# Ranks within a group as sums of signs on ScalarE, and 14 node groups moved from the message sweep to the third edge sweep

### Which function is being tuned?

```python
edge_index = jnp.stack([src, dst])
x = _layernorm(x + _L0_gnn_ref(x, edge_index, edge_attr_128, ...), axis=-1)   # messages, two-layer update, inner norm
x = _layernorm(x + _L1_gnn_ref(x, edge_index, ...), axis=-1)                  # two mean aggregations (SAGE)
x = _layernorm(x + _L2_gnn_ref(x, edge_index, edge_weight, ...), axis=-1)     # two weighted aggregations (GCN)
x = _layernorm(x + _L3_gnn_ref(x, edge_index, ...), axis=-1)                  # batch norm, attention, softmax over edges of one src
...
# in L3: segment sums over src, so the kernel sorts the edges by src
emax = jax.ops.segment_max(e, src, num_segments=N)
denom = jax.ops.segment_sum(ee, src, num_segments=N)
out = jax.ops.segment_sum(attn[:, None] * mapped[dst], src, num_segments=N)
```

### What does the change do?

The count of earlier equal digits in a group is no longer made by itself. Each edge gets a key, digit x 512 + position in the group; ScalarE takes the sign of (own key - 0.5 - key of each of the 512 edges) and sums it, for each of 4 columns. Half of that sum, plus 256, is the number of smaller keys in the group. The bin starts are corrected for it: the group's own edges of lower bins are subtracted (`before`/`ones` matmuls on the histogram), and the 256 is added. The keys are float32 rows that are broadcast to 128 partitions by DMA, beside the float16 digits that are still loaded for the lookup.

Node groups: 36 instead of 50 in the message sweep, 50 instead of 36 in the third edge sweep, where the edge stream has 5 slots instead of 6 and the dense stream 5 instead of 4. In the message sweep the addition of `ln_b` to the gathered rows moves from GpSimd to VectorE. Several lists of estimated times change.

```diff
-        digit = [dram(f"digit{n}", [EP]) for n in range(2)]
+        key_row = [dram(f"key_row{n}", [EP]) for n in range(2)]
+        own_key = [dram(f"own_key{n}", [EP]) for n in range(2)]
...
-        earlier = sb("earlier", [P, J, GR], BF16)
+        in_group = sb("in_group", [EG, GR])
...
# once for each of the two passes of the sort
+                link(dve, nc.vector.scalar_tensor_tensor(out=key[:], in0=low_f[:], scalar=float(GR), in1=in_group[:],
+                                                         op0=ALU.mult, op1=ALU.add))
+                nc.vector.tensor_scalar(low_f[:], key[:], -0.5, None, ALU.add)
...
# bin_bases
-                    link(dve, nc.vector.memset(lower[:], 0.0))
+                    link(dve, nc.vector.memset(lower[:], GR / 2 / P))
...
-                        link(dve, nc.vector.tensor_scalar(first[:, c, :], first[:, c, :], spare[:, c:c + 1], None, ALU.add))
+                        link(dve, nc.vector.scalar_tensor_tensor(out=first[:, c, :], in0=first[:, c, :], scalar=spare[:, c:c + 1],
+                                                                 in1=spare[:, P + c * EG:P + (c + 1) * EG],
+                                                                 op0=ALU.add, op1=ALU.subtract))
...
+                    for c in range(chunks):
+                        for other in range(c + 1):
+                            ins = nc.tensor.matmul(spare[:, P + c * EG:P + (c + 1) * EG], (before if other == c else ones)[:],
+                                                   hist[:, other, :], start=(other == 0), stop=(other == c))
+                    ins.then_inc(bases_ready, 1)
...
# rank_stream
-                sp.dma_start(dig_col[b][:], dram_vec(digit[n], row)).then_inc(LD.sem[b], 16)
+                sp.dma_start(key[b][:], key_row[n][bass.ds(row, GR)].partition_broadcast(P)).then_inc(LD.sem[b], 16)
+                sp.dma_start(own[b][:], dram_vec(own_key[n], row)).then_inc(LD.sem[b], 16)
...
-                elif step.startswith("inner"):
-
-                    j = int(step[-1])
-                    if j:
-                        dve.wait_ge(*DV.done(f"inner{j - 1}", k, b))
-                    nc.vector.scalar_tensor_tensor(out=same[b][:], in0=dig[b][:], scalar=dig_col[b][:, j:j + 1],
-                                                   in1=earlier[:, j, :], op0=ALU.is_equal, op1=ALU.mult,
-                                                   accum_out=inner[b][:, j:j + 1]).then_inc(DV.sem[b], 1)
...
-                    dve.wait_ge(*DV.done(f"inner{J - 1}", k, b))
-                    nc.vector.tensor_tensor(above[b][:], bank[:, 0:2 * J:2], inner[b][:], ALU.add).then_inc(DV.sem[b], 1)
+                    dve.wait_ge(*AC.done(f"under{J - 1}", k, b))
+                    nc.vector.scalar_tensor_tensor(out=above[b][:], in0=under[b][:], scalar=0.5, in1=bank[:, 0:2 * J:2],
+                                                   op0=ALU.mult, op1=ALU.add).then_inc(DV.sem[b], 1)
...
+            def act_part(act, step, k, b):
+
+                j = int(step[-1])
+                if j:
+                    act.wait_ge(*AC.done(f"under{j - 1}", k, b))
+                else:
+                    act.wait_ge(*LD.all(k, b))
+                nc.scalar.activation(signs[b][:], key[b][:], ACT.Sign, bias=own[b][:, j:j + 1], scale=-1.0,
+                                     accum_out=under[b][:, j:j + 1]).then_inc(AC.sem[b], 1)
...
# message_stream
-                elif step == "xb":
-                    pool.wait_ge(*GA.all(k, b))
-                    nc.gpsimd.tensor_tensor(xb[b][:], tr[b][:], ln_b[:], ALU.add).then_inc(PO.sem[b], 1)
...
+                elif step == "xb":
+                    dve.wait_ge(*PE.done("tT", k, b))
+                    dve.wait_ge(*DV.done("z0", k, b))
+                    ins = nc.vector.tensor_tensor(tr[b][:], tr[b][:], ln_b[:], ALU.add)
                 elif step == "ln0_x":
                     dve.wait_ge(*DV.done("ln0_w", k, b))
-                    dve.wait_ge(*PO.done("xb", k, b))
-                    ins = nc.vector.tensor_tensor(z[b][:], z[b][:], xb[b][:], ALU.add)
+                    ins = nc.vector.tensor_tensor(z[b][:], z[b][:], tr[b][:], ALU.add)
...
-        dense_shares = (50, 36, 27, 47, DG - 160)
+        dense_shares = (36, 36, 27, 47, DG - 146)
...
# third edge sweep
-            sweep(timed(edge_stream(part, lanes[0:6], ring, 3), 0,
+            sweep(timed(edge_stream(part, lanes[0:5], ring, 3), 0,
...
-                  timed(dense_stream(part, lanes[6:10], ring, dense_from[4], dense_shares[4]), 0.496,
+                  timed(dense_stream(part, lanes[5:10], ring, dense_from[4], dense_shares[4]), 0.87,
```

More of the change, by code:

```diff
@@ L35 @@
 class Lane:
-    KINDS = ("pe_done", "act_done", "dve_done", "pool_done", "loaded", "listed", "gathered", "scattered", "stored")
+    KINDS = ("pe_done", "act_done", "dve_done", "loaded", "listed", "gathered", "scattered", "stored")
     NODE_KINDS = ("pe_done", "act_done", "dve_done", "loaded", "listed", "scattered", "stored")
@@ L49, in kinds @@
         return Lane.NODE_KINDS if n < 10 else Lane.INDEX_KINDS
-    INDEX_KINDS = ("pe_done", "dve_done", "loaded", "listed", "gathered", "scattered", "stored")
+    INDEX_KINDS = ("pe_done", "act_done", "dve_done", "loaded", "listed", "gathered", "scattered", "stored")
     def __init__(self, sem, n, kinds):
@@ L386, in _ @@
                 nc.gpsimd.memset(ones[:], 1.0).then_inc(const_ready, 1)
-                nc.gpsimd.memset(earlier[:], 1.0).then_inc(const_ready, 1)
+                pool.iota(in_group[:], pattern=[[1, GR]], base=0, channel_multiplier=0,
+                          allow_small_or_imprecise_dtypes=True).then_inc(const_ready, 1)
                 nc.gpsimd.memset(last_group_keep[:], 1.0).then_inc(const_ready, 1)
@@ L412, in _ @@
                     nc.vector.memset(t[:], 0.0)
-                dve.wait_ge(const_ready, 9)
+                dve.wait_ge(const_ready, 8)
                 dve.wait_ge(weights_in, weights_total)
@@ L486, in build @@
             low_i = tile("low_i", I32)
-            low_f = tile("low_f")
+            low_f, key = tile("low_f"), tile("key")
             low_h = tile("low_h", F16)
@@ L508, in _ @@
                 sp.dma_start(block_view(sorted_dst_row), int_total[:]).then_inc(vectors_written, 16)
-                sp.dma_start(block_view(digit[0]), low_f[:]).then_inc(vectors_written, 16)
+                sp.dma_start(block_view(key_row[0]), key[:]).then_inc(vectors_written, 16)
+                sp.dma_start(block_view(own_key[0]), low_f[:]).then_inc(vectors_written, 16)
                 sp.dma_start(block_view(digit_row[0]), low_h[:]).then_inc(vectors_written, 16)
-                sp.wait_ge(vectors_written, 13 * 16)
+                sp.wait_ge(vectors_written, 14 * 16)
             @block.gpsimd
@@ L876, in _ @@
                     nc.tensor.matmul(spare[:, 0:chunks], before[:], totals[:], start=True, stop=False)
-                    nc.tensor.matmul(spare[:, 0:chunks], ones[:], lower[:], start=False, stop=True)\
-                      .then_inc(bases_ready, 1)
+                    nc.tensor.matmul(spare[:, 0:chunks], ones[:], lower[:], start=False, stop=True)
+                    for c in range(chunks):
[3 more added lines that the diff above has]
+                    ins.then_inc(bases_ready, 1)
         def rank_stream(part, lanes, n, chunks, bank):
@@ L884, in rank_stream @@
             hot, = tiles(part, f"rank{n}", slots, "hot", shape=(chunks, GR), dt=BF16)
-            same, = tiles(part, f"rank{n}", slots, "same", dt=BF16)
-            dig_col, inner, above = tiles(part, f"rank{n}", slots, "dig_col", "inner", "above", shape=(J,))
+            signs, = tiles(part, f"rank{n}", slots, "signs", dt=BF16)
+            key, = tiles(part, f"rank{n}", slots, "key")
+            own, under, above = tiles(part, f"rank{n}", slots, "own", "under", "above", shape=(J,))
             rank, = tiles(part, f"rank{n}", slots, "rank", shape=(J,), dt=I32)
             rec, = tiles(part, f"rank{n}", slots, "rec", shape=(J * 4,), dt=I32)
-            LD = Steps(lanes, "loaded", ["digits", "columns", "records"], 16)
-            DV = Steps(lanes, "dve_done", [f"hot{c}" for c in range(chunks)] + [f"inner{j}" for j in range(J)] + ["above", "rank"])
+            LD = Steps(lanes, "loaded", ["digits", "keys", "own", "records"], 16)
+            AC = Steps(lanes, "act_done", [f"under{j}" for j in range(J)])
+            DV = Steps(lanes, "dve_done", [f"hot{c}" for c in range(chunks)] + ["above", "rank"])
             PE = Steps(lanes, "pe_done", ["lookup"])
@@ L947, in rank_stream @@
             chain = [("sp", "load", 4)] + [("dve", f"hot{c}", 0.55) for c in range(chunks)]
-            chain += [("dve", f"inner{j}", 0.81) for j in range(J)]
+            chain += [("act", f"under{j}", 0.8) for j in range(J)]
             chain += [("pe", "lookup", 1.5), ("dve", "above", .3), ("dve", "rank", .3), ("pool", "scatter", 10)]
```

(86 more changed lines are left out.)

9 lines of the change are left out of this document (3 added, 6 removed).

### Where does the old version spend its time?

The page is one execution under the profiler, slowest core; times in us unless marked ns, Lnnn a source line. Parts: engine busy times, 40 slices in busy tenths (PEclk is TensorE's granted clock), DMA queues, the critical chain, the costliest instruction groups (busy, mean ns, idle before and its releaser), DMA issues. The chain is left out here.

```text
span 5253.9 us, 72046 instructions
## 1 busy us (share of the span) xinstructions
PE 4369.0 (83%) x14426; PEld 2244.0 (43%) x14426; DVE 3922.5 (75%) x8552; ACT 3121.6 (59%) x6420; POOL 3171.7 (60%) x2996
## 2 busy tenths in 40 slices
PE   3999979999995999958888688884999995776665
PEld 1444434444442444424443344432555553444443
DVE  4888858888886988957777899994777773555554
ACT  2777746666663666637777455552777773444443
POOL 3766645555552766643332566653777776777776
PEclk9999989999997999979999899997999997767766
DMA  3777854455543766647886677744655552222221
GB/s 75 167 162 167 169 114 101 99 103 103 102 93 82 156 152 150 140 93 190 205 206 153 153 174 176 170 105 104 162 160 157 157 158 77 53 55 54 55 54 42
DMA packets 1548381, 663.39 MB, mean 126 GB/s; under 512 B 1276482, under 2 KB 1367633, under 8 KB 1547950
## 3 DMA queue, kind: packets, MB, share of 16 engines
q1 hardware_dynamic: 1454302, 524.51, 44.0%
q0 software_dynamic: 93824, 136.24, 10.6%
HBM read 430.83 MB, written 235.44 MB: 127 GB/s over the span
## 5 line engine op out<-in xcount | busy, mean ns | idle before, releaser
L608 POOL DMA_INDIRECT edge_sr<-table,edge_s_idx x784 | 800.1, 1021 | 733.1 <-DMA edge_s_idx<-src_row 456.1
L636 PE MATMUL bank<-dense__hT,ones 128*128 128x512 f32 x1568 | 800.6, 604 | 32.7 <-ACT dense__hT L1195 31.5
L1198 ACT ACTIVATE dense__inv<-bank,eps 128x512 f32<-128x512 f32 x784 | 537.3, 686 | 291.9 <-PE bank L636 291.0
L1195 ACT ACTIVATE dense__hT<-dense__z 128x512 f32<-128x512 f32 x784 | 490.4, 625 | 274.9 <-DVE dense__z L1225 272.1
L613 POOL DMA_INDIRECT record<-rank_rec,rank_rank x392 | 434.8, 1109 | 343.5 <-DVE rank_rank L926 238.1
L1225 DVE SCALAR_TENSOR_TENSOR dense__z<-bank,centred_col,dense__xc 128x512 f32<-128x512 f32 x588 | 435.1, 741 | 261.7 <-PE bank L636 255.8
L636 PE MATMUL bank<-dense__xT,w_upd_x 128*128 128x512 f32 x392 | 220.3, 645 | 266.1 <-DVE dense__xT L1214 250.0
L636 PEld LDWEIGHTS bank<-dense__hT,ones 128*128 128x128 f32 x1568 | 279.4, 193 | 331.5 <-issue 255.9
L608 POOL DMA_INDIRECT msg_tr<-in_x_dram,msg_t_idx x196 | 186.7, 953 | 362.2 <-DMA msg_t_idx<-dst_gather_idx 261.8
L1192 ACT ACTIVATE dense__hT<-bank,c_sage_b 128x512 f32<-128x512 f32 x196 | 134.6, 687 | 352.5 <-PE bank L636 352.4
L608 POOL DMA_INDIRECT chain_xr<-in_x_dram,chain_idx x196 | 195.7, 998 | 159.0 <-DMA chain_idx<-src_gather_idx 110.0
(11 more groups left out here) (338 smaller groups left out, 11765.0 us busy)
## 6 DMA issues: line engine op xcount, KB each, us to landing
dense__xr<-in_x_dram SPq DMA_DIRECT2D x784, 64.0 KB
edge_tr<-table SPq DMA_DIRECT2D x196, 256.0 KB
edge_scale<-edge_rows SPq DMA_DIRECT2D x196, 256.0 KB
out_dram<-dense__xr SPq DMA_DIRECT2D x592, 64.0 KB
table<-chain_h SPq DMA_DIRECT2D x98, 256.0 KB
dense__free<-free_rows SPq DMA_DIRECT2D x196, 128.0 KB
edge_mask<-same_rows SPq DMA_DIRECT2D x196, 128.0 KB
table<-edge_tr SPq DMA_DIRECT2D x98, 256.0 KB
```

Of the source, the lines that this page charges most:

```text
L608: pool.indirect_dma_start(out=rows_out, out_offset=None, in_=source, in_offset=bass.IndirectOffsetOnAxis(ap=idx[:, j:j + 1], axis=0)).then ...
L636: ins = nc.tensor.matmul(target[:], weight[:], xT[:], start=(n == 0), stop=(n == len(terms) - 1))
L1195: ins = nc.scalar.activation(hT[b][:], z[b][:], ACT.Square)
L1198: ins = nc.scalar.activation(inv[b][:], bank[:], ACT.Abs_reciprocal_sqrt, bias=eps[:], scale=1.0 / D)
```

### How fast was the old version?

| | |
|---|---|
| time, median of 3 runs | 5258.61 us (5251.96 to 5265.66) |
| profiled execution, its own time | 5255.62 us |
| its span | 5253.9 us |
| TensorE (PE) busy | 4369.0 us, 83% |
| VectorE (DVE) busy | 3922.5 us, 75% |
| ScalarE (ACT) busy | 3121.6 us, 59% |
| GpSimd (POOL) busy | 3171.7 us, 60% |
| mean granted TensorE clock | 0.916 |

### Faster or slower?

Change in run time: -1.6%.

The change makes the kernel faster: 5176.38 us (median of 4 runs, 5164.9 to 5177.26) against 5256.07 us of the kernel before in the same runs, a ratio of 0.984 (0.982 to 0.986), or 80 us. The forecast was 5190 us.

A forecast was written before the change was run, and what follows sets the result against it. TensorE was taken to bound the message sweep, and the third edge sweep after the change, with ScalarE close behind. Terms -125 + 70 - 20 + 5 = -70 us gave 5190 us, range 5125 to 5255; faster 0.78.

The forecast's parts named there:

- Message sweep, forecast -125 us: Message sweep: TensorE bounds it; fourteen node groups fewer take 140 us off, 15 us given back at the end: -125 us.
- Third edge sweep, forecast +70 us: Third edge sweep: the bound moves to TensorE, 676 us at 96% plus 25 us of start is 730 us: +70.
- Slower by the third sweep keeping TensorE at 81%: Third edge sweep: ScalarE and larger DMA load hold TensorE's share; sweep 835 us, +175, kernel 5315 us; slower 0.12.
- First edge sweep, forecast -20 us: First edge sweep: VectorE falls to 410 us from 555 while TensorE's 581 stays: -20 us.
- The rest, forecast +5 us: Larger key loads and small matmuls add 5 us.
- The sign pass: Third edge sweep: ScalarE gains 196 sign passes at about 0.63 + 0.19 us, 160 us in all.
- the 76 of the forecast: Message sweep: VectorE loses 110 us of passes and gains 34 us for GpSimd's addition, from 784 to 708 us.

### Why was the prediction right, and where its sizes were off?

**The main cause.** The message sweep was bound by TensorE, and 14 node groups fewer took 149 us of TensorE's work and 134 us of time out of it. The third edge sweep took those groups for 40 us, although they brought 125 us of TensorE's work with them. It could do so for two reasons, and the whole gain needs both: the signs took the count off VectorE, which had been full there, and a fifth node slot let groups be loaded every 13.7 us instead of 17.3 (589.6 us over 43 loads, and 537.5 over 31). Every engine takes one group of every slot in an iteration, and an iteration takes 69 us before and after; it now carries five node groups instead of four. With the signs alone the kernel took 5257 us against 5256, no gain at all. With the move and the fifth slot alone, and the count still on VectorE, it took 5237 us, and an iteration of the third sweep 73 us. With signs and move but four node slots and six edge slots in that sweep, and its old lists, it took 5320 us, worse than before. The new lists do not do it by themselves: with them, the signs and four node slots, but without the move, it took 5302 us. All together: 5176.

**Message sweep, forecast -125 us, measured -134.** The prediction held that TensorE bounds it and that 14 groups are worth 140 us of TensorE, and gave back 15 us for the end of the sweep, where message groups run with no node groups beside them. TensorE lost 149 us and the stage 134, so 15 us are indeed given back: TensorE's idle time in the sweep grew from 52 us to 67. Most of it lies at the end: until 1200 us TensorE is busy 490 of 498 us, after that 256 of 315.

```profile
702.00:1200.00 498.00, 490.33 (x1387) 235.75 (x1388) 420.53 (x1112) 345.68 (x625) 236.60 (x236) 0.99 0.51 107
1200.00:1515.00 315.00, 255.81 (x752) 121.93 (x751) 262.50 (x799) 165.87 (x308) 155.96 (x156) 0.95 0.42 95
```

**Third edge sweep, forecast +70 us, measured +40.** This is the term that was mis-sized. The direction was right: the bound moves from VectorE to TensorE. The size was wrong in two places. The sweep before was read as 660 us where the marks give 673, and a node group was priced at 10 us of TensorE where this sweep pays 9.0 (125.5 us over 14; the message sweep 10.7), so that TensorE's work came to 662 us and not 676. The idle time was as forecast: 51 us (713 less 662) against 54. One more trace has the same code in this sweep (only the `ln_b` addition of the message sweep is back on GpSimd), and there it took 720.6 us, so the +40 is known to some 8 us.

**What the prediction did not see.** It took full VectorE to be the only thing that held the third sweep. The slots held it at the same pace: 4 slots with a turn of 69 us are a group every 17.3 us, and with the signs alone that pace stayed (17.4) though VectorE was down to 81%. What keeps an iteration at 69 us with no engine full, the chain of a slot's steps or their order, is not shown. The added slot was in the diff, and the sum gave it no weight; it came out right only because the change has the slot in it, and that is luck. The first theory after the result made the same mistake, and priced the signs alone at a gain of about 90 us; they gave none.

**Slower by the third sweep keeping TensorE at 81%.** The prediction gave this as its strongest way to slower, with ScalarE and the DMA load as the reason, and 5315 us. It did not come to pass: TensorE is at 93% there (662 of 713 us). With four node slots instead of five it did: TensorE was busy 718 of 877 us, 82%, and the kernel took 5320 us. So the price was near (it had the sweep at 835 us) and the reason was another: the share hung on the slots.

**First edge sweep, forecast -20 us, measured -19.** VectorE's work fell from 564 us to 439 and TensorE's stayed (583 and 582), so that only TensorE's idle time could shrink, from 97 us to 80. Not all of it comes from the signs: with the new lists and the count still on VectorE the sweep took 673 us, 7 less than before.

**The rest, forecast +5 us, measured +22.** Start, second and fourth edge sweep and attention became 4 to 8 us longer each in the traces. The fourth sweep differs in its lists of times alone, and took 850 to 853 us in all six traces that had the new lists, with or without the signs or the move, against 844 before.

**The total.** The forecast of 5190 us lies 14 us from the 5176 measured, closer than its terms: the third sweep came out 30 us below its term, the message sweep 9 below, the rest 17 above.

**The sign pass.** It was put (pass and read of the sum) at 0.63 + 0.19 us; it takes 0.72 + 0.20. From the groups by line of the third sweep after (count, then busy us and mean ns):

```profile
L943 ACT ACTIVATE rank_signs<-rank_key,rank_own 128x512 bf16<-128x512 f32 x187 | 135.1, 723 | 1.5
...
L943 ACT ACTIVATION_READ_ACCUMULATOR rank_signs<-rank_key,rank_own 128x1 f32 x187 | 37.0, 198 | 0.0
```

The pass that it was priced by, a sum of squares, took 630 ns and has no bias column; the sign pass has one (and writes bfloat16 instead of float32). The Trainium skill, "ScalarE: Activation LUTs" (What ACT_TABLE_LOAD costs), says that each column operand adds about 93 ns; the trace agrees, 723 less 630 is 93. ScalarE is not the bound there (23.4 of 25 us where TensorE has 25.0), and no loss of time by it shows. Sign needed no table of its own either: both traces have the same 99 table loads.

### What carries over to other kernels?

A sweep in which one engine is full may be held at the same pace by its buffers. The turn of a buffer (load to next load) divided by the number of buffers is always the time per group, and while an engine is full the turn holds the waits for that engine too, so the division alone tells nothing. It tells something where no engine is full: here a turn took 62 us in another sweep of the same kernel and 69 us in the run in which VectorE had been freed, and only more buffers brought more groups into it. Count the groups that an iteration carries before counting on what a freed engine would give. Work moved between two stages paid here only when the stage that took it had both the engine time and the buffers: the engine time alone gave 0%, the move and the buffers alone 0.4%, engine time and move without the buffer cost 1.4%, and all together gave 1.6%.

### What did the runs show of the hardware that was not expected?

In the kernel before, GpSimd's addition of 1.28 us ran just beside VectorE's scan of the messages (45 of 49 times), and the scan then took 2.1 us; with the addition gone from GpSimd it takes 1.28 every time, as did the 4 that ran clear of it before. One such pair in the timeline of before, and the scan's durations (min/median/max, ns) before and after:

```profile
1004.08 1.28 POOL L1319 TENSOR_TENSOR msg_xb<-msg_tr,ln_b 128x512 f32<-128x512 f32 x1
1004.30 2.15 DVE L1365 TENSOR_TENSOR_SCAN msg_agg<-msg_mask,msg_agg,msg_eT 128x512 f32<-128x512 bf16 x1
...
L1365 DVE TENSOR_TENSOR_SCAN msg_agg<-msg_mask,msg_agg,msg_eT x49: 1274/2135/2989, 718.0 to 1583.4; 128x512 f32<-128x512 bf16 x49
```

```profile
L1378 DVE TENSOR_TENSOR_SCAN msg_agg<-msg_mask,msg_agg,msg_eT x49: 1272/1277/1282, 722.2 to 1478.5; 128x512 f32<-128x512 bf16 x49
```

The scan reads both of its inputs from SBUF. The addition started 0.22 us ahead of it and had 1.06 us to go; the scan took 0.87 us more than alone. In 44 of the 45 pairs the scan ends 1.08 to 1.10 us after the addition, with starts from 0.63 us ahead of it to 0.49 us behind it; in the last one the scan was 0.79 us ahead, took 1.28 us, and the addition took 1.54. The run with the addition back on GpSimd shows the same on another instruction. There VectorE's own addition to the messages overlaps GpSimd's in 32 of 49 cases and takes 1.94 us or more, and 0.69 in the other 17. One pair, and the durations (min/median/max, ns):

```profile
1010.25 1.94 DVE L1404 TENSOR_TENSOR msg_sr<-msg_sr,msg_xb 128x512 f32<-128x512 f32 x1
...
1010.35 1.29 POOL L1338 TENSOR_TENSOR msg_xb<-msg_tr,ln_b 128x512 f32<-128x512 f32 x1
...
L1404 DVE TENSOR_TENSOR msg_sr<-msg_sr,msg_xb x49: 691/2028/2042, 743.5 to 1498.4; 128x512 f32<-128x512 f32 x49
```

The Trainium skill, "SBUF — State Buffer" (SBUF: two separate sides), says that GpSimd and a VectorE operation with two SBUF inputs lock a shared pair of ports against each other for a whole instruction; the trace agrees, since one of the two waits for the other in all of these pairs. Which of them waits does not follow from the recorded starts alone: a VectorE pass that started up to 0.63 us ahead was still the one to wait. So VectorE's work in the message sweep fell by 111 us and not by the 76 of the forecast: its own new additions (49 of 0.69 us) were paid by the shorter scans (49 of about 0.9 us less). TensorE bounds that sweep, so little of it can show in the time: with the addition back on GpSimd the sweep took 10 us longer, and the kernel 5179 us against 5176.
